# Splitting the gelu's result from PSUM in a mixture-of-experts kernel, with the turned tile copied on ScalarE

## The chip, the cores and the metric

The kernel runs on one core of one Trainium2 chip. The metric is the device time of one execution in microseconds (us). Engines are called by their names: TensorE (PE, its weight loads PEld), VectorE (DVE), ScalarE (ACT), GpSimd (POOL) and SyncE (SP), which issues most of the DMAs.

## The reference

The input is 32 images of 128 channels and 14 x 14 pixels. The first part normalises each pixel over its channels and mixes each pixel over up to five frames of a clip of eight, with softmax weights for each of four heads; the result is added to the input. The second part is a mixture of experts on the 6272 tokens (pixels):

```
logits = xf @ Wr                     # 8 experts
w, idx = top_k(softmax(logits), 2)   # two experts for each token
for each expert e:
    h   = gelu(xf @ W1[e])           # 128 -> 512
    acc = acc + g[:, e] * (h @ W2[e])  # 512 -> 128
out = x + acc
```

All is float32 in the reference.

## The kernel before

The work has three stages. **Stage one** (to about 168 us) goes clip by clip (four clips): pixels are normalised, mixed over the frames, turned to token rows, and routed. For each token and each of its two experts a place in a list of that expert is worked out (`route`, `place`), and GpSimd scatters the token's row there with an indirect DMA of 128 rows (`dispatch`, L314; 98 of them, 24 for each of the first three clips, 26 for the last).

**Stage two** is the expert loop. The lists are cut into 56 tiles of 256 rows, each of one expert; a table in SBUF gives the expert and the first row of every tile. Rows are kept as two float16 halves (high and low part), and so are both weights and the hidden layer, so each product is three float16 matmuls. For tile i:

- SyncE loads its rows into one of eight rooms `xg` (`load`, L252). The room is free once the results of tile i - 8 have been scattered, so the load waits on the semaphore of that scatter. Tiles 0 to 15 hold only rows of the first clips and may be loaded early; for tile 16 and on, all scatters of L314 must have landed too.
- TensorE turns the rows (`turn`, L591, four transposes into one of two PSUM banks `ps_t`), three tiles ahead.
- VectorE copies the turned tile to SBUF (`keep_turned`, L912).
- TensorE multiplies with the first weights (`up`, L602 to L604, twelve matmuls into two of four PSUM banks `ps_h`), two tiles ahead.
- ScalarE applies the gelu (`gelu`, L467), from PSUM into a float32 buffer `hf` in SBUF.
- VectorE splits `hf` (`split`): L916 writes the scaled high half `hhi` in float16, L918 the remainder `hlo`.
- TensorE multiplies with the second weights (`down`, L616 to L618, 24 matmuls).
- ScalarE copies the result to SBUF with the gate as scale (L480, two instructions).
- GpSimd scatters the 256 result rows with two indirect DMAs (`combine`, L340).

There is no scheduler: the order on each engine is the order of the program, written out by hand, and semaphores tie the engines together. The loop on TensorE, ScalarE and VectorE is unrolled by eight; iteration i is

```
PE:  turn(i+3); wait gelu(i); up(i+2); wait split(i); down(i)
ACT: wait split(i); gelu(i+2); wait down(i); two result copies (i)
DVE: wait down(i-1); split(i+1); wait up(i); keep_turned(i+3)
```

On GpSimd the scatters of the last clip (26 of L314) have the result scatters of tiles 0 to 5 between them, one tile after every third; those of the later tiles follow. Ahead of the loop VectorE copies the turned tiles 0 and 1, works out the late part of the table (`late_table`), copies tile 2 and splits tile 0. SyncE writes eight blocks of pad rows once that table is there (L266).

**Stage three** (from about 381 us) reads the scattered results back, adds the two of each token, turns them and adds them to the input.

Of the kernel before, what the change touches and what calls it, by code (L numbers as in the profile page):

```python
# [8 lines left out]
F16 = mybir.dt.float16  # L9
# [3 lines left out]
ALU = mybir.AluOpType  # L13
ACT = mybir.ActivationFunctionType
# [3 lines left out]
CLIPS, T, C, PX = 4, 8, 128, 196  # L18
# [8 lines left out]
E, F, FC = 8, 512, 4  # L27
HIST = J2 + 1
ROW = C + 2
MT, SUB = 256, 2  # L30
REGION = TOK + MT
SLOT_TILES = 2 * TOK // MT + E - 1
UN = 8
ITERS = SLOT_TILES // UN
AHEAD = 3
# [49 lines left out]
def metaformer(nc, x, conv_wT, wr, w1, w2, consts, out):  # L85
    with ExitStack() as ctx:
        def sb(name, shape, dt=F32):
            return ctx.enter_context(nc.sbuf_tensor(name, shape, dt))

        def sem(name):  # L90
            return ctx.enter_context(nc.semaphore(name))
# [29 lines left out]
        zscale = sb("zscale", [C, 1])  # L121
        hscale = sb("hscale", [C, 1])
# [10 lines left out]
        pr = sb("pr", [C, sum(TAPG.values()) * C])  # L133
# [53 lines left out]
        def cells(room, at, n, count):  # L187
            return [room[:, at + r * n:at + (r + 1) * n] for r in range(count)]

        xg = [a.rearrange("p (s w) -> p s w", s=SUB) for a in cells(xa_all[0], 0, SUB * ROW, UN)]  # L190
        hf = cells(pr, 0, FC * MT, 2)
        hhi = [a.bitcast(F16) for a in cells(pr, 2 * FC * MT, FC * MT // 2, 2)]
        hlo = [a.bitcast(F16) for a in cells(pr, 3 * FC * MT, FC * MT // 2, 2)]
        xT = [a.bitcast(F16) for a in cells(pr, 4 * FC * MT, MT, 4)]
        ysb = [a.rearrange("p (s c) -> p s c", s=SUB) for a in cells(pr, 5 * FC * MT, SUB * C, UN)]


        YB = JH * C
# [10 lines left out]
        ps_t = [ps[:, 5 * k, 0:MT].bitcast(F16) for k in range(2)]  # L209
        ps_h = [ps[:, 1 + 2 * k:3 + 2 * k, :] for k in range(2)]  # L210
# [20 lines left out]
        s_T, s_xTc, s_F1, s_gelu = sem("tile_transposed"), sem("tile_halves"), sem("hidden"), sem("gelu")  # L231
        s_hh, s_split, s_F2, s_ye = sem("hidden_hi"), sem("hidden_split"), sem("expert_out"), sem("expert_out_kept")
# [128 lines left out]
        def _(act):  # L361
# [85 lines left out]
            for n in range(CLIPS):  # L447
# [12 lines left out]
                if n == CLIPS - 2:  # L460
                    act.wait_ge(s_wsc, 1)
                    for k, (wf, hi) in enumerate(((w1f, w1hi), (w2f, w2hi))):
                        nc.scalar.activation(hi[:], wf, ACT.Copy, scale=wscale[:, k:k + 1]).then_inc(s_whi, 1)

            def gelu(i, k):
                act.wait_ge(s_F1, i + 1)
                nc.scalar.activation(hf[k].rearrange("p (u f) -> p u f", u=2), ps_h[k], ACT.Gelu,  # L467
                                     scale=zscale[:, 0:1]).then_inc(s_gelu, 1)

            for i in range(2):  # L470
                gelu(i, i)
            with act.Fori(0, ITERS) as it:
                for r in range(UN):
                    i = it * UN + r
                    act.wait_ge(s_split, i + 1)
                    gelu(i + 2, r % 2)
                    act.wait_ge(s_F2, i + 3)
                    act.wait_ge(s_ysc[r], it * (SUB * 16) + 16)
                    for u in range(SUB):
                        ins = nc.scalar.activation(ysb[r][:, u, :], ps_y[r % 2][u], ACT.Copy,  # L480
                                                   scale=xg[r][:, u, C + 1:C + 2])
                    ins.then_inc(s_ye, 1)

        @block.tensor
        def _(pe):
# [94 lines left out]
            def experts(i, count):  # L580

                return nc.values_load_multi_w_load_instructions(
                    table[0:1, ds(i, count)], engines=[mybir.EngineType.PE], min_val=0, max_val=(E - 1) * F,
                    skip_runtime_bounds_check_because="the table holds F times a count of at most E - 1")[1]

            def turn(i, r, it):
                pe.wait_ge(s_xg[r % UN], (it + r // UN) * 16 + 16)
                pe.sem_inc(s_tgo, 1)
                for h in range(2):
                    for u in range(SUB):  # L590
                        ins = nc.tensor.transpose(ps_t[r % 2][:, (h * SUB + u) * C:(h * SUB + u + 1) * C],  # L591
                                                  xg[r % UN][:, u, 0:C].bitcast(F16)[:, h * C:(h + 1) * C], ident16[:])
                ins.then_inc(s_T, 1)
# [11 lines left out]
                ins.then_inc(s_F1, 1)  # L605

            def down(i, r, w):
                pe.wait_ge(s_split, i + 1)
                pe.wait_ge(s_ye, i + 1)
                hi = [w2hi[:, ds(w + c * C, C)] for c in range(FC)]  # L610
                lo = [w2lo[:, ds(w + c * C, C)] for c in range(FC)]
                for u in range(SUB):
                    for c in range(FC):
                        cut = slice(c * MT + u * C, c * MT + (u + 1) * C)
                        hh, hl, dst = hhi[r % 2][:, cut], hlo[r % 2][:, cut], ps_y[r % 2][u]
                        nc.tensor.matmul(dst, hh, hi[c], start=(c == 0), stop=False)  # L616
                        nc.tensor.matmul(dst, hh, lo[c], start=False, stop=False)  # L617
                        ins = nc.tensor.matmul(dst, hl, hi[c], start=False, stop=(c == FC - 1))  # L618
                ins.then_inc(s_F2, 1)
# [12 lines left out]
            with pe.Fori(0, ITERS) as it:  # L632
                w = experts(it * UN, UN + AHEAD - 1)
                for r in range(UN):
                    i = it * UN + r
                    pe.wait_ge(s_xTc, i + 2)
                    turn(i + AHEAD, r + AHEAD, it)
                    pe.wait_ge(s_gelu, i + 1)
                    up(i + 2, r + 2, w[r + 2])
                    down(i, r, w[r])  # L640


            pe.wait_ge(s_ye, 2 + SLOT_TILES)
            pe.wait_ge(s_gelu, SLOT_TILES + 2)
            for h in range(HALVES):
                pe.wait_ge(s_ys, h + 1)
                if h >= 4:
                    pe.wait_ge(s_of, h - 3)
                for j in range(JH):
                    ins = nc.tensor.transpose(ps_o[h % 4][:, j // 4, (j % 4) * P2:(j % 4 + 1) * P2],  # L650
                                              yq[h][0][:, j * C:(j + 1) * C], ident[0:P2, 0:P2])
                ins.then_inc(s_yt, 1)

        @block.vector
        def _(dve):
# [11 lines left out]
            def then(ins):  # L667
                did(ins)
                settle()

            TT, TS, STT, RED = nc.vector.tensor_tensor, nc.vector.tensor_scalar, nc.vector.scalar_tensor_tensor, nc.vector.tensor_reduce
# [181 lines left out]
            def late_table():  # L853

                then(TT(nall[:], carry[:], region0, ALU.subtract))
                count_tiles(nall[:], 0, ALU.is_gt)
                then(TT(skip[:], used[:, 1:E + 1], ntile[:], ALU.subtract))
                then(TS(skip[:], skip[:], float(MT), None, ALU.mult))
                then(TT(ntile[:], ntile[:], used[:, 0:E], ALU.subtract))
                then(TS(moved0[:], used[0:1, 0:1], float(MT), None, ALU.mult))  # L860
                table_part(EARLY, NTAB - EARLY, ntile[:], moved0[:])
                nc.vector.tensor_copy(table[:, 2 * NTAB:], carry[0:1, :]).then_inc(s_tab, 1)
# [44 lines left out]
            weight_rest(1, w2f, w2hi, w2lo)  # L907


            def keep_turned(i, r):  # L910
                dve.wait_ge(s_T, i + 1)
                nc.vector.tensor_copy(xT[r % 4], ps_t[r % 2]).then_inc(s_xTc, 1)  # L912

            def split(i, k):
                dve.wait_ge(s_gelu, i + 1)
                TS(hhi[k], hf[k], hscale[:, 0:1], None, ALU.mult).then_inc(s_hh, 1)  # L916
                dve.wait_ge(s_hh, i + 1)
                STT(out=hlo[k], in0=hf[k], scalar=hscale[:, 0:1], in1=hhi[k],  # L918
                    op0=ALU.mult, op1=ALU.subtract).then_inc(s_split, 1)

            for i in range(AHEAD):
                if i == 2:
                    late_table()
                keep_turned(i, i)
            split(0, 0)
            with dve.Fori(0, ITERS) as it:
                for r in range(UN):
                    i = it * UN + r
                    dve.wait_ge(s_F2, i + 2)
                    split(i + 1, (r + 1) % 2)  # L930
                    dve.wait_ge(s_F1, i + 1)
                    keep_turned(i + AHEAD, r + AHEAD)


            def sums(h):
# [46 lines left out]
```

## Time and profile before

| | |
|---|---|
| runs | 418.0 us median of 3 (417.45 to 418.49) |
| the profiled execution | 418.51 us, its span 416.6 us |
| mean granted clock of TensorE | 0.823 |
| TensorE (matmul) | 296.1 us busy, 71% of the span |
| VectorE | 293.9 us, 71% |
| GpSimd | 253.9 us, 61% |
| ScalarE | 189.9 us, 46% |

The shares are averages over three stages with different limits. All times in the rows below are microseconds from the start of the span, durations included unless marked ns. An idle time in square brackets is that of the engine just before the instruction, with what ended it; "issue" is time in which the engine waited for nothing that the profile shows. A clock of 1.00 is TensorE's full 2.4 GHz, 0.50 the lower level of 1.2 GHz. Times of GpSimd are rough.

### The profile page before, as it was taken

The page shows a single profiled execution, that of the slowest core. Times are in us where ns is not written, and L with a number is a line of the kernel's source. Part 1 is how long each engine was busy: PE and PEld are TensorE (multiplying, and loading weights), DVE is VectorE, ACT ScalarE, POOL GpSimd, SP SyncE. Part 2 cuts the span into 40 slices and gives each one's busy share as a digit, 9 for nine tenths or more (in the row PEclk, how much of TensorE's full clock was granted, in tenths as well). Part 3 has the DMA queues.
Part 4 walks back from the last instruction along what each step waited for, and adds up shares of the span by engine and source line. Part 5 has one row for each costly group of instructions (what it writes and reads, how often), then busy time and mean ns, then how long its engine had stood idle before and what let it go on. Part 6 is the DMA issues. An engine that isn't in the chain of part 4 may idle for free.

```text
span 416.6 us, 9459 instructions
## 1 busy us (share of the span) xinstructions
PE 296.1 (71%) x2960; PEld 271.4 (65%) x2961; DVE 293.9 (71%) x555; ACT 189.9 (46%) x471; POOL 253.9 (61%) x228
## 2 busy tenths in 40 slices
PE   3759977786683550378346399999999999995262
PEld 3649966676673440268235398998989899894151
DVE  0298799999899939898142448787878878784293
ACT  2993365363444653246032236565655656563000
POOL 5000003787787877877777777777777777777000
PEclk9965597596595585599698979999999999999565
DMA  8950000111111151133221223333233222320898
GB/s 264 350 150 1 0 2 13 39 46 46 47 38 46 41 148 38 38 91 105 65 71 57 76 83 96 90 88 90 83 85 89 84 78 85 83 82 1 299 390 237
DMA packets 38916, 39.70 MB, mean 95 GB/s; under 512 B 6048, under 2 KB 31906, under 8 KB 38896
## 3 DMA queue, kind: packets, MB, share of 16 engines
q1 hardware_dynamic: 28624, 21.77, 18.4%
q0 software_dynamic: 7040, 13.10, 9.4%
q10 hardware_dynamic: 3232, 4.59, 3.5%
q8 instruction: 9, 0.15, 0.2%
q14 instruction: 11, 0.09, 0.1%
HBM read 22.08 MB, written 18.27 MB: 97 GB/s over the span
## 4 chain that ended last, share of the span: by engine, by line
PE 40%; DVE 27%; issue 10%; POOL 8%; ACT 5%; DMA 5%; SPq 1%; POOLq 1%; ACTq 0%; DVEq 0%
DVE pr L722 6%; PE ps L524 6%; PE ps L602 5%; PE ps L617 5%; PE ps L618 5%; PE ps L616 5%; PE ps L603 5%; PE ps L604 5%; POOL slot_rows L314 4%; POOL expert_rows L340 4%; PE ps L591 3%; ACT junk L388 2%; DMA w1hi<-expert_rows 2%; DVE xh L761 2%; SPq L289 1%
## 5 line engine op out<-in xcount | busy, mean ns | idle before, releaser
L314 POOL DMA_INDIRECT slot_rows<-rows,idx x98 | 122.9, 1254 | 91.2 <-DVE idx L812 61.7
L340 POOL DMA_INDIRECT expert_rows<-pr,xa x112 | 124.8, 1115 | 38.2 <-issue 32.9
L467 ACT ACTIVATE pr<-ps,zscale 128x1024 f32<-128x1024 f32 x58 | 64.6, 1113 | 96.8 <-PE ps L604 96.8
L616 PE MATMUL ps<-w2hi,pr 128*128 x448 | 79.4, 221 | 0.0
L617 PE MATMUL ps<-w2lo,pr 128*128 x448 | 79.3, 221 | 0.0
L618 PE MATMUL ps<-w2hi,pr 128*128 x448 | 79.3, 221 | 0.0
L916 DVE TENSOR_SCALAR pr<-pr,hscale 128x1024 f16<-128x1024 f32 x57 | 42.9, 753 | 46.9 <-PE ps L618 46.9
L918 DVE SCALAR_TENSOR_TENSOR pr<-pr,hscale 128x1024 f16<-128x1024 f32 x57 | 73.2, 1284 | 2.0
L602 PE MATMUL ps<-pr,w1hi 128*128 128x256 f16 x232 | 65.7, 283 | 0.2 <-DVE pr L912 0.2
L524 PE MATMUL ps<-ident,pr 98*128 98x98 f32 x336 | 59.4, 358 | 8.8 <-DVE pr L743 8.8
L603 PE MATMUL ps<-pr,w1hi 128*128 128x256 f16 x232 | 65.5, 283 | 0.0
L604 PE MATMUL ps<-pr,w1lo 128*128 128x256 f16 x232 | 65.4, 282 | 0.0
L524 PEld LDWEIGHTS ps<-ident,pr 98*128 98x128 f32 x336 | 57.2, 268 | 11.2 <-DVE pr L743 9.6
L591 PE MATMUL ps<-ident,xa 128*128 128x128 f16 x236 | 23.8, 227 | 41.1 <-issue 19.7
L617 PEld LDWEIGHTS ps<-w2lo,pr 128*128 128x128 f16 x448 | 44.3, 99 | 0.9
L616 PEld LDWEIGHTS ps<-w2hi,pr 128*128 128x128 f16 x448 | 44.3, 99 | 0.8
L591 PEld LDWEIGHTS ps<-ident,xa 128*128 128x128 f16 x236 | 16.2, 102 | 43.1 <-issue 43.0
L618 PEld LDWEIGHTS ps<-w2hi,pr 128*128 128x128 f16 x448 | 44.2, 99 | 0.0
L480 ACT ACTIVATE pr<-ps,xa 128x128 f32<-128x128 f32 x112 | 35.0, 364 | 14.9 <-PE ps L618 14.9
L912 DVE COPY pr<-ps 128x512 f16<-128x512 f16 x59 | 24.7, 418 | 16.7 <-PE ps L591 16.7
L722 DVE TENSOR_TENSOR pr<-xa,ex 98x2048 f32<-98x2048 f32 (+4 forms) x20 | 34.0, 1750 | 0.0
L505 PE MATMUL ps<-centre,x_all 128*98 128x148 f32 x128 | 24.3, 350 | 4.7 <-ACT xa L382 4.2
(141 smaller groups left out, 415.8 us busy)
## 6 DMA issues: line engine op xcount, KB each, us to landing
xa<-slot_rows SPq DMA_DIRECT2D x59, 130.0 KB, 2.2
big<-expert_rows SPq DMA_DIRECT2D x9, 448.0 KB, 7.4
x_all<-in_x SPq DMA_DIRECT2D x3, 784.0 KB, 14.2
big<-in_L_ffn_W ACTq DMA_DIRECT2D x1, 2048.0 KB, 13.0
out<-x_all SPq DMA_DIRECT2D x4, 490.0 KB, 7.0
expert_rows<-pr,xa POOLq DMA_INDIRECT x112, 2.3
slot_rows<-rows,idx POOLq DMA_INDIRECT x98
out<-x_all SPq DMA_DIRECT2D x3, 392.0 KB, 9.1
```

What stands on the lines that cost most here:

```text
L314: nc.gpsimd.indirect_dma_start(slot_dram, bass.IndirectOffsetOnAxis(idx[b][:, j, q:q + 1], 0), rows[b][:, j, q, :], None).then_inc(s_sc[b] ...
L340: nc.gpsimd.indirect_dma_start(y_dram, bass.IndirectOffsetOnAxis(xg[r][:, u, C:C + 1].bitcast(U32), 0), ysb[r][:, u, :], None, bounds_chec ...
L467: nc.scalar.activation(hf[k].rearrange("p (u f) -> p u f", u=2), ps_h[k], ACT.Gelu, scale=zscale[:, 0:1]).then_inc(s_gelu, 1)
L524: ins = nc.tensor.matmul(ps_b[j // 4][:, (j % 4) * P1:(j % 4 + 1) * P1], P[k][:, g, :], ident[0:P1, 0:P1], start=False, stop=(last and j % ...
L602: nc.tensor.matmul(dst, hi, xhi, start=True, stop=False)
L603: nc.tensor.matmul(dst, hi, xlo, start=False, stop=False)
L604: ins = nc.tensor.matmul(dst, lo, xhi, start=False, stop=True)
L616: nc.tensor.matmul(dst, hh, hi[c], start=(c == 0), stop=False)
L617: nc.tensor.matmul(dst, hh, lo[c], start=False, stop=False)
L618: ins = nc.tensor.matmul(dst, hl, hi[c], start=False, stop=(c == FC - 1))
L722: return TT(P[k].rearrange("p j (h r) -> p j h r", h=HEADS), xa[n % 2][:, 0:TAPG[k], HK:].rearrange("p j (h r) -> p j h r", h=HEADS), bc(b ...
L918: STT(out=hlo[k], in0=hf[k], scalar=hscale[:, 0:1], in1=hhi[k], op0=ALU.mult, op1=ALU.subtract).then_inc(s_split, 1)
```

## The change

The buffer `hf` goes. The gelu writes its result over its input in the PSUM banks `ps_h`. VectorE's two split instructions read it there, the first as its only tensor, the second together with `hhi` from SBUF. Since those banks are now in use until the split has read them, `up(i+2)` waits for the split of tile i and no longer for its gelu, and `down(i)` has no wait of its own for the split. The copy of the turned tile goes from VectorE to ScalarE, ahead of the gelu in its order. Ahead of the loop VectorE therefore works out the late table without a copy in front of it, and ScalarE copies tiles 0, 1 and 2 between its first two gelus. After the loop TensorE waits for the last split and the last copy as well. The other buffers move together in the room that `hf` leaves. The order in iteration i becomes

```
PE:  turn(i+3); wait split(i); up(i+2); down(i)
ACT: keep_turned(i+3); gelu(i+2); wait down(i); two result copies (i)
DVE: wait down(i-1); split(i+1)
```

```diff
         xg = [a.rearrange("p (s w) -> p s w", s=SUB) for a in cells(xa_all[0], 0, SUB * ROW, UN)]
-        hf = cells(pr, 0, FC * MT, 2)
...
@@ -462,17 +461,22 @@
                     for k, (wf, hi) in enumerate(((w1f, w1hi), (w2f, w2hi))):
                         nc.scalar.activation(hi[:], wf, ACT.Copy, scale=wscale[:, k:k + 1]).then_inc(s_whi, 1)
 
+            def keep_turned(i, r):
+                act.wait_ge(s_T, i + 1)
+                nc.scalar.copy(xT[r % 4], ps_t[r % 2]).then_inc(s_xTc, 1)
+
             def gelu(i, k):
                 act.wait_ge(s_F1, i + 1)
-                nc.scalar.activation(hf[k].rearrange("p (u f) -> p u f", u=2), ps_h[k], ACT.Gelu,
-                                     scale=zscale[:, 0:1]).then_inc(s_gelu, 1)
-
+                nc.scalar.activation(ps_h[k], ps_h[k], ACT.Gelu, scale=zscale[:, 0:1]).then_inc(s_gelu, 1)
+
+            keep_turned(0, 0)
             for i in range(2):
+                keep_turned(i + 1, i + 1)
                 gelu(i, i)
             with act.Fori(0, ITERS) as it:
                 for r in range(UN):
                     i = it * UN + r
-                    act.wait_ge(s_split, i + 1)
+                    keep_turned(i + AHEAD, r + AHEAD)
                     gelu(i + 2, r % 2)
                     act.wait_ge(s_F2, i + 3)
                     act.wait_ge(s_ysc[r], it * (SUB * 16) + 16)
@@ -605,7 +609,6 @@
                 ins.then_inc(s_F1, 1)
 
             def down(i, r, w):
-                pe.wait_ge(s_split, i + 1)
                 pe.wait_ge(s_ye, i + 1)
                 hi = [w2hi[:, ds(w + c * C, C)] for c in range(FC)]
                 lo = [w2lo[:, ds(w + c * C, C)] for c in range(FC)]
@@ -635,13 +638,15 @@
                     i = it * UN + r
                     pe.wait_ge(s_xTc, i + 2)
                     turn(i + AHEAD, r + AHEAD, it)
-                    pe.wait_ge(s_gelu, i + 1)
+                    pe.wait_ge(s_split, i + 1)
                     up(i + 2, r + 2, w[r + 2])
                     down(i, r, w[r])
 
 
             pe.wait_ge(s_ye, 2 + SLOT_TILES)
             pe.wait_ge(s_gelu, SLOT_TILES + 2)
+            pe.wait_ge(s_split, SLOT_TILES + 1)
+            pe.wait_ge(s_xTc, SLOT_TILES + AHEAD)
             for h in range(HALVES):
                 pe.wait_ge(s_ys, h + 1)
                 if h >= 4:
@@ -907,29 +912,21 @@
             weight_rest(1, w2f, w2hi, w2lo)
 
 
-            def keep_turned(i, r):
-                dve.wait_ge(s_T, i + 1)
-                nc.vector.tensor_copy(xT[r % 4], ps_t[r % 2]).then_inc(s_xTc, 1)
-
             def split(i, k):
                 dve.wait_ge(s_gelu, i + 1)
-                TS(hhi[k], hf[k], hscale[:, 0:1], None, ALU.mult).then_inc(s_hh, 1)
+                hi, lo = (a[k].rearrange("p (u f) -> p u f", u=2) for a in (hhi, hlo))
+                TS(hi, ps_h[k], hscale[:, 0:1], None, ALU.mult).then_inc(s_hh, 1)
                 dve.wait_ge(s_hh, i + 1)
-                STT(out=hlo[k], in0=hf[k], scalar=hscale[:, 0:1], in1=hhi[k],
+                STT(out=lo, in0=ps_h[k], scalar=hscale[:, 0:1], in1=hi,
                     op0=ALU.mult, op1=ALU.subtract).then_inc(s_split, 1)
 
-            for i in range(AHEAD):
-                if i == 2:
-                    late_table()
-                keep_turned(i, i)
+            late_table()
             split(0, 0)
             with dve.Fori(0, ITERS) as it:
                 for r in range(UN):
                     i = it * UN + r
                     dve.wait_ge(s_F2, i + 2)
                     split(i + 1, (r + 1) % 2)
-                    dve.wait_ge(s_F1, i + 1)
-                    keep_turned(i + AHEAD, r + AHEAD)
 
 
             def sums(h):
```

## Rows read from the trace of the kernel before

**Rows 1.** Stretches: from:to, us, busy PE, PEld, DVE, ACT, POOL, PEclk, DMA, GB/s

```profile
220.00:240.00 20.00, 9.86 (x115) 8.52 (x114) 6.96 (x8) 5.21 (x9) 15.73 (x15) 0.88 0.23 66
240.00:242.00 2.00, 2.00 (x12) 1.42 (x10) 0.42 (x1) 0.00 (x0) 1.39 (x3) 0.50 0.12 41
300.00:320.00 20.00, 19.22 (x266) 18.07 (x264) 15.87 (x21) 11.19 (x20) 15.03 (x14) 1.00 0.32 91
```

**Rows 2.** Timeline, one tile of the stream, three engines: start us, us, engine, line, operation

```profile
302.25 0.10 PEld L602 LDWEIGHTS ps<-pr,w1hi 128*128 x1
...
302.28 0.62 ACT L480 ACTIVATE pr<-ps,xa 128x128 f32<-128x128 f32 x2 [0.23 <-PE ps L618]
...
302.29 0.75 DVE L916 TENSOR_SCALAR pr<-pr,hscale 128x1024 f16<-128x1024 f32 x1 [0.47 <-PE ps L618]
303.07 1.28 DVE L918 SCALAR_TENSOR_TENSOR pr<-pr,hscale 128x1024 f16<-128x1024 f32 x1
...
303.82 1.11 ACT L467 ACTIVATE pr<-ps,zscale 128x1024 f32<-128x1024 f32 x1 [0.91 <-PE ps L604]
...
304.27 0.42 DVE L912 COPY pr<-ps 128x512 f16<-128x512 f16 x1
...
305.13 0.10 PEld L602 LDWEIGHTS ps<-pr,w1hi 128*128 x1
```

**Rows 3.** Timeline of GpSimd in the same tile

```profile
302.65 1.25 POOL L340 DMA_INDIRECT expert_rows<-pr,xa  x1 [0.31 <-issue]
304.20 1.02 POOL L340 DMA_INDIRECT expert_rows<-pr,xa  x1 [0.30 <-issue]
```

**Rows 4.** Timeline around 142 to 149 us, VectorE and GpSimd

```profile
142.05 4.49 DVE L883 SCALAR_TENSOR_TENSOR w1lo<-big,wscale,w1hi 128x4096 f16<-128x4096 f32 x1
146.45 1.97 DVE L749 TENSOR_TENSOR x_all<-ps,x_all 128x392 f32<-128x392 f32 x4
...
142.96 4.41 POOL L314 DMA_INDIRECT slot_rows<-rows,idx  x1 [0.30 <-issue]
147.67 0.96 POOL L314 DMA_INDIRECT slot_rows<-rows,idx  x1 [0.30 <-issue]
```

**Rows 5.** GpSimd's two lines (min/median/max ns), then their busy us in one stretch, in order

```profile
L314 POOL DMA_INDIRECT slot_rows<-rows,idx x98: 954/963/4412, 68.7 to 235.9; - x98
...
L340 POOL DMA_INDIRECT expert_rows<-pr,xa x112: 983/1018/1689, 198.7 to 383.2; - x112
...
180.10:235.60 55.50, 31.80 (x27) 0.91 0.27 79
...
180.10:235.60 55.50, 12.02 (x12) 0.91 0.27 79
```

**Rows 6.** Timeline: last scatter of tile 5, then the turns of tiles 13 and 14

```profile
234.57 0.99 POOL L340 DMA_INDIRECT expert_rows<-pr,xa  x1 [0.30 <-issue]
...
239.53 0.58 PE L591 MATMUL ps<-ident,xa 128*128 128x128 f16 x4 [3.69 <-issue]
...
245.03 0.60 PE L591 MATMUL ps<-ident,xa 128*128 128x128 f16 x4
```

**Rows 7.** Groups by line and form, reads of PSUM: xcount, busy us, mean ns, idle before

```profile
L945 DVE SCALAR_TENSOR_TENSOR x_all<-ps,yscale,x_all 128x512 f32<-128x512 f32 x7 | 5.2, 746 | 0.7 <-PE ps L650 0.7
...
L382 ACT COPY xa<-ps 98x444 f32<-98x444 f32 x20 | 10.3, 513 | 12.6 <-PE ps L505 12.6
```

**Rows 8.** Timeline of ScalarE and GpSimd: the first kept tile, tile 48 and the last tile

```profile
185.41 0.62 ACT L480 ACTIVATE pr<-ps,xa 128x128 f32<-128x128 f32 x2 [0.49 <-PE ps L618]
...
360.26 0.63 ACT L480 ACTIVATE pr<-ps,xa 128x128 f32<-128x128 f32 x2 [0.32 <-PE ps L618]
...
361.74 1.37 POOL L340 DMA_INDIRECT expert_rows<-pr,xa  x1 [1.33 <-ACT pr L480]
...
380.29 0.62 ACT L480 ACTIVATE pr<-ps,xa 128x128 f32<-128x128 f32 x2 [0.23 <-PE ps L618]
...
381.94 0.98 POOL L340 DMA_INDIRECT expert_rows<-pr,xa  x1 [0.30 <-issue]
```

More of the change, by code:

```diff
@@ L190, in metaformer @@
         xg = [a.rearrange("p (s w) -> p s w", s=SUB) for a in cells(xa_all[0], 0, SUB * ROW, UN)]
-        hf = cells(pr, 0, FC * MT, 2)
[L192 to L195, printed above, removed]
+        hhi = [a.bitcast(F16) for a in cells(pr, 0, FC * MT // 2, 2)]
+        hlo = [a.bitcast(F16) for a in cells(pr, FC * MT, FC * MT // 2, 2)]
+        xT = [a.bitcast(F16) for a in cells(pr, 2 * FC * MT, MT, 4)]
+        ysb = [a.rearrange("p (s c) -> p s c", s=SUB) for a in cells(pr, 3 * FC * MT, SUB * C, UN)]
         YB = JH * C
```

## The prediction

> **What bounds the kernel now.** I first read the stretches [rows 1], then one tile of the expert loop on each engine [rows 2, 3], then GpSimd's own lines [rows 5]. There are two regimes.
>
> Late in the 56-tile loop, as from 300 to 320 us, the tiles form a stream and TensorE is the bound: it is busy 19.22 of 20 us at clock 1.00 [rows 1], and the first layer of one tile begins at 302.25, of the next at 305.13 [rows 2], a period of 2.88 us. VectorE uses 0.75 + 1.28 + 0.42 = 2.45 us of it and waits 0.47 us for TensorE; ScalarE uses 0.62 + 1.11 = 1.73 us [rows 2].
>
> Ahead of the stream TensorE is busy 9.86 of 20 us, while GpSimd is full: 15.73 us busy plus fifteen gaps of 0.30 us between its indirect DMAs make 20.2 us [rows 1, 3]. Its queue holds the last token scatters (L314) and, between them, the result scatters of tiles 0 to 5 (L340). A tile is loaded into the room of the tile eight before it, so tile 13 needs the scatter of tile 5: that one ends at 234.57 + 0.99 = 235.56 us, and TensorE turns tile 13 at 239.53 us [rows 6]. The 3.97 us between are landing, load and hand-offs. From 239.53 on TensorE does not pause for loads again: iterations 10 to 55, 46 tiles, run one behind another. Whatever moves the scatter of tile 5 moves everything behind it.
>
> Why are those DMAs slow? Rows 4 show it in the extreme: a scatter issued during the 4.49 us VectorE operation L883, which reads two tensors from SBUF, takes 4.41 us and ends 0.83 us after it (142.96 + 4.41 = 147.37 against 146.54). The next, issued during the L749 additions, which read one tensor from PSUM and one from SBUF, takes 0.96 us, the usual value of L314 (median 963 ns) [rows 4, 5]. In the loop the same thing happens in small: the scatter at 302.65 is issued within L916 (302.29 to 303.04) and takes 1.25 us, again ending 0.86 us after that operation; the one at 304.20 meets the end of L918 (304.35) and takes 1.02 us [rows 2, 3]. Alone it takes 0.983 us [rows 5]. So both halves of the split hold GpSimd up.
>
> **The change, part by part.** *Split from PSUM (L916, L918).* L918 then reads one operand from PSUM and one from SBUF, the form of L749, and of L945, which takes 746 ns for 512 elements [rows 7]; L918 takes 1.28 us for 1024 [rows 2]. The fixed part is the same: at (1280 - 746) / 512 = 1.04 ns per element it is 746 - 534 = 212 ns. I keep 1.28 us. L916 reads float32 from PSUM with no second tensor, which the trace does not show. Bounds: 0.75 us if it keeps its pace, 1.28 us if it falls to L945's pace per element. I take 1.28, because L945 is the nearest row on PSUM with the same scalar operand; the pair is then 2.59 us with the 0.03 us gap between them [rows 2], against 2.06 us before.
>
> On that step the Trainium skill bears (VectorE: DVE Perf Modes, section "Why PSUM operands drop a tier"): a float32 operand in PSUM cannot use the two-port mode, so it runs at one element per cycle. By it the pair costs 2.59 us, by the row of before 2.06 us, and only by it does the operation also let the shared port go. The same page (section "The TRN2 errata") speaks against the change: reading PSUM is to cost VectorE 62 cycles more per operation, about 65 ns by its 0.96 GHz, an estimate that makes the pair 2.72 us; L945 against L918 shows no such difference [rows 2, 7].
>
> *VectorE's share of a tile* is then 2.59 us and a hand-off of about 0.03 us, 2.62 us, because the copy L912 (0.42 us) leaves it. That fits in 2.88 us with 0.26 us over. Cost on the path: nothing, covered by TensorE.
>
> *Copy of the turned tile on ScalarE.* L382 copies 444 elements from PSUM in 513 ns [rows 7]; scaled to 512 that is 0.59 us. ScalarE's tile becomes 0.62 + 0.59 + 1.11 = 2.32 us. In the queue it stands behind the two result copies and ahead of the gelu: 302.28 + 0.62 + 0.59 is 303.5, with hand-offs 303.6, and the gelu cannot start before the first layer ends, 303.82 [rows 2]. So the gelu is not delayed, and the copy is needed only a tile later. Cost: nothing; without that cover at most 0.59 us a tile.
>
> *Gelu into PSUM.* Same 1024 elements; I take 1.11 us; a few hundredths either way are hidden.
>
> *First layer of tile i+2 waits for the split of tile i* instead of its gelu, as both now live in those banks. Queued behind this wait on TensorE are that first layer, the second layer of tile i and all later tiles; ScalarE's gelu and VectorE's next split wait for them. The loop it closes takes two tiles: first layer to gelu 1.57 us (302.25 to 303.82), gelu 1.11, VectorE 2.62, some 0.1 of hand-offs, 5.4 us against 2 x 2.88 = 5.76 [rows 2]. It fits. The second layer loses its wait for the split, which the earlier one contains.
>
> *Before the loop* the late table moves ahead of the copies and so does not wait for the turned tiles. Tile 0's results are kept at 185.41 + 0.62 = 186.03 us and scattered from 198.7 on [rows 5, 8], a wait of 12.7 us on GpSimd's queue: nothing is gained. The pad writes on SP's queue follow that table and start a little earlier; the tile loads behind them still wait for the scatters. No DMA is added, and none is moved past another.
>
> *GpSimd, the term that counts.* Between 180.1 us (the split starts there) and the end of tile 5's scatter it runs 27 L314 in 31.80 us and 12 L340 in 12.02 us. Unheld they would take 27 x 0.963 = 26.00 and 12 x 0.983 = 11.80 us [rows 5]: 5.80 + 0.22 = 6.0 us are holds. With neither half of the split reading two SBUF tensors, I take all of it as gone. TensorE's stream then begins 6.0 us earlier and has the same length.
>
> *The end.* The last tile's results are kept at 380.29 + 0.62 = 380.91 us, and its first scatter is issued at 381.94, since GpSimd was a tile's work behind [rows 8]. At 2 x (0.983 + 0.30) = 2.57 us a tile against 2.88 it catches up. What then remains is the wait's own latency: at least some tenths, at most the 0.85 us of tile 48, where GpSimd did wait (360.89 to 361.74) [rows 8]. The gain lies between 0.2 and 0.8 us; I take 0.5.
>
> Sum: the profiled execution took 418.5 us (span 416.6 and 1.9 around it); 418.5 - 6.0 - 0.5 = 412.0. The median of the runs shown is 418.0, half a microsecond below that execution, so the forecast for a median is 411.5 us.
>
> **Rivals.**
> *The holds stay.* If L916 keeps its fast form on PSUM, or the operand left in SBUF (the high half, the scalar) is enough to hold GpSimd, the 6.0 us largely remain, or the longer L916 holds longer. For it: L916 did hold in its present form. Against: L749 with its one SBUF operand left a scatter at 0.96 us [rows 4]. I price it at a gain of 1.0 us: 417.0. It is the case in which the change does not do what the sum rests on.
>
> *TensorE also loses a slow tile.* Iteration 10 lasts 5.50 us (239.53 to 245.03) and not 2.88, its clock being 0.50 in 240 to 242 after 3.69 us of idleness [rows 1, 6]. Shorter pauses could leave it at full clock; but tile 14 cannot be loaded before one L314 and two L340 more, 1.26 + 2.57 = 3.83 us, so at most 5.50 - 3.83 = 1.7 us are to be had: 409.8.
>
> *A little is given back*: VectorE at 2.95 us a tile would cost 46 x 0.07 = 3.2 us: 414.7.
>
> *VectorE becomes the bound* (the slower side). Its place is the stream, its price 46 tiles x (pair + 0.03 - 2.88). The gain is eaten at 2.88 + 6.5 / 46 = 3.02 us, that is when each operation takes 1.48 us and not 1.28. At 1.53 us each, 3.12 us a tile, it costs 11.0: 422.5. For it: L916 on PSUM has no row, and ScalarE writes and TensorE fills neighbouring banks meanwhile. Against: L945 at 746 ns.
>
> **How the numbers follow.** Forecast 0.58 (410.5 to 412.5), slow tile saved as well 0.14, a little given back 0.09, holds stay 0.11, VectorE bound 0.08. A measurement of this kernel tells about 0.3% (1.25 us) from no change. Faster: 0.58 + 0.14 + 0.09 and 0.01 of the holds, 0.82; within: 0.10; slower: 0.08. The range 409.3 to 415.2 takes in the first three and leaves out the last two.
>
> **What would show it.** Right: L314 and L340 at 0.96 to 0.99 us in the loop, without the alternation of 1.25 and 1.02; the first period of 2.88 us some 6 us earlier; L916 near 1.28 us, the ScalarE copy near 0.6; GpSimd waiting for ScalarE on most tiles. Wrong: scatters still of 1.25 us (the holds stay), or a period above 2.88 us with VectorE never waiting.

## The result, and the profile after

The changed kernel takes 411.96 us in the median of four runs (410.49 to 413.31); the kernel before, on the same chips, 418.25 (417.45 to 419.10). The ratio is 0.985, 95% interval 0.981 to 0.989. The profiled execution took 412.50 us with a span of 410.6, against 418.51 and 416.6.

First the groups of instructions by line and form (the lines moved: L918 and L920 are the two halves of the split, L470 the gelu, L466 the copy of the turned tile):

```profile
L920 DVE SCALAR_TENSOR_TENSOR pr<-ps,hscale,pr 128x1024 f16<-128x1024 f32 x57 | 73.2, 1284 | 2.0
L918 DVE TENSOR_SCALAR pr<-ps,hscale 128x1024 f16<-128x1024 f32 x57 | 73.2, 1284 | 46.5 <-PE ps L621 45.1 <-ACT ps L470 1.3
...
L470 ACT ACTIVATE ps<-ps,zscale 128x1024 f32<-128x1024 f32 x58 | 63.1, 1088 | 34.5 <-PE ps L608 34.1 <-issue 0.4
...
L466 ACT COPY pr<-ps 128x512 f16<-128x512 f16 x59 | 34.4, 585 | 24.0 <-PE ps L595 24.0
```

Both halves now read PSUM and take 1284 ns; the first took 0.75 us, the second 1.28 us before [rows 2]. The gelu into PSUM takes 1088 ns (1.11 us before), the copy 585 ns on ScalarE (0.42 us on VectorE). One tile of the stream, as a timeline of VectorE, ScalarE and GpSimd:

```profile
293.07 1.28 DVE L918 TENSOR_SCALAR pr<-ps,hscale 128x1024 f16<-128x1024 f32 x1 [0.27 <-PE ps L621]
294.39 1.28 DVE L920 SCALAR_TENSOR_TENSOR pr<-ps,hscale,pr 128x1024 f16<-128x1024 f32 x1
295.95 1.28 DVE L918 TENSOR_SCALAR pr<-ps,hscale 128x1024 f16<-128x1024 f32 x1 [0.27 <-PE ps L621]
...
293.07 0.62 ACT L484 ACTIVATE pr<-ps,xa 128x128 f32<-128x128 f32 x2 [0.25 <-PE ps L621]
293.59 0.58 ACT L466 COPY pr<-ps 128x512 f16<-128x512 f16 x1
294.61 1.09 ACT L470 ACTIVATE ps<-ps,zscale 128x1024 f32<-128x1024 f32 x1 [0.43 <-PE ps L608]
...
292.96 0.98 POOL L339 DMA_INDIRECT expert_rows<-pr,xa  x1 [0.30 <-issue]
294.66 0.98 POOL L339 DMA_INDIRECT expert_rows<-pr,xa  x1 [0.71 <-issue]
```

The period is 2.88 us as before (293.07 to 295.95), and VectorE still waits 0.27 us of it for TensorE. ScalarE's copy ends at 294.17, ahead of the gelu at 294.61. GpSimd's two scatters both take 0.98 us, and before the second pair it pauses 0.71 us and not 0.30, where it took 1.25 and 1.02 us without a longer pause before [rows 3]. The profile names no releaser for this pause. That GpSimd now waits for work follows from the times: a pair takes 2 x (0.98 + 0.30) = 2.56 us, and a tile 2.88.

GpSimd's two lines over the whole run, token scatters (L313) and result scatters (L339), min/median/max in ns:

```profile
L313 POOL DMA_INDIRECT slot_rows<-rows,idx x98: 954/958/4412, 69.2 to 230.2; - x98
...
L339 POOL DMA_INDIRECT expert_rows<-pr,xa x112: 980/983/1003, 195.6 to 377.0; - x112
```

The maximum of the result scatters fell from 1689 to 1003 ns [rows 5]. That of the token scatters is unchanged: 4412 ns belongs to stage one, which the change does not touch. The busy time of the two lines in the stretch from the first of the 39 scatters to the end of tile 5's:

```profile
180.40:229.90 49.50, 25.88 (x27) 0.86 0.31 88
...
180.40:229.90 49.50, 11.95 (x12) 0.86 0.31 88
```

25.88 and 11.95 us for the same 27 and 12 instructions, where it was 31.80 and 12.02 [rows 5]: 6.0 us less. Last, the timeline of the hand-over to the stream, and of the end:

```profile
228.88 0.99 POOL L339 DMA_INDIRECT expert_rows<-pr,xa  x1 [0.30 <-issue]
...
234.11 0.38 PE L595 MATMUL ps<-ident,xa 128*128 128x128 f16 x4 [3.42 <-issue]
...
238.66 0.39 PE L595 MATMUL ps<-ident,xa 128*128 128x128 f16 x4
...
374.28 0.62 ACT L484 ACTIVATE pr<-ps,xa 128x128 f32<-128x128 f32 x2 [0.25 <-PE ps L621]
...
375.76 0.98 POOL L339 DMA_INDIRECT expert_rows<-pr,xa  x1 [0.60 <-issue]
```

Tile 5's scatter ends at 229.87 (235.56 before), tile 13 is turned at 234.11 (239.53), tile 14 at 238.66 (245.03) [rows 6], the last tile's results are kept at 374.90 (380.91), and its first scatter is issued at 375.76 (381.94) [rows 8].

The 6.0 us between the spans of the two profiled executions add up as follows. GpSimd's first scatter came 0.52 us later (68.67 and 69.19), since stage one differed a little. The holds from the first scatter of the program to tile 5's, counted as time above 0.963 us (token scatters) or 0.985 us (result scatters) an instruction, fell from 28.8 to 22.5 us. So tile 5 was 5.7 us earlier. The way from there to the turn of tile 13 took 4.24 us and not 3.97; iteration 10 took 4.55 and not 5.50; the stream gave back 0.36 us, and the end gained 0.17. Up to the last tile's first scatter that makes 6.2 us (381.94 and 375.76); what follows it took 0.2 us longer.

### The profile page after: what moved, and what is told of

It is laid out like the page before. It is cut to its first block, busy times and chain, and to the rows that moved or that the text cites. A ratio compares the mean times of both kernels' runs of the same rounds, so it can differ in the third digit from the quotient of the medians.

```text
span 410.6 us, 9376 instructions
## 1 busy us (share of the span) xinstructions
PE 297.5 (72%) x2960; PEld 273.0 (66%) x2961; DVE 303.6 (74%) x496; ACT 218.1 (53%) x530; POOL 233.1 (57%) x228
## 4 chain that ended last, share of the span: by engine, by line
PE 40%; DVE 28%; issue 10%; POOL 7%; DMA 6%; ACT 5%; SPq 2%; POOLq 0%; ACTq 0%; DVEq 0%
DVE pr L727 6%; PE ps L606 5%; PE ps L528 5%; PE ps L608 5%; PE ps L607 5%; PE ps L619 5%; PE ps L621 5%; PE ps L620 5%; POOL expert_rows L339 4%; POOL slot_rows L313 3%; PE ps L595 3%; DMA w1lo<-expert_rows 3%; ACT junk L387 2%; DVE xh L766 2%; SPq L288 2%
## 5 line engine op out<-in xcount | busy, mean ns | idle before, releaser
L313 POOL DMA_INDIRECT slot_rows<-rows,idx x98 | 116.8, 1192 | 91.8 <-DVE idx L817 62.2
L339 POOL DMA_INDIRECT expert_rows<-pr,xa x112 | 110.2, 984 | 52.3 <-issue 42.1
L918 DVE TENSOR_SCALAR pr<-ps,hscale 128x1024 f16<-128x1024 f32 x57 | 73.2, 1284 | 46.5 <-PE ps L621 45.1
L470 ACT ACTIVATE ps<-ps,zscale 128x1024 f32<-128x1024 f32 x58 | 63.1, 1088 | 34.5 <-PE ps L608 34.1
L619 PE MATMUL ps<-w2hi,pr 128*128 x448 | 80.8, 223 | 0.0
L621 PE MATMUL ps<-w2hi,pr 128*128 x448 | 80.6, 223 | 0.0
L920 DVE SCALAR_TENSOR_TENSOR pr<-ps,hscale,pr 128x1024 f16<-128x1024 f32 x57 | 73.2, 1284 | 2.0
L528 PE MATMUL ps<-ident,pr 98*128 98x98 f32 x336 | 56.9, 348 | 7.3 <-DVE pr L748 7.3
L528 PEld LDWEIGHTS ps<-ident,pr 98*128 98x128 f32 x336 | 54.7, 258 | 9.9 <-DVE pr L748 8.3
L466 ACT COPY pr<-ps 128x512 f16<-128x512 f16 x59 | 34.4, 585 | 24.0 <-PE ps L595 24.0
L484 ACT ACTIVATE pr<-ps,xa 128x128 f32<-128x128 f32 x112 | 35.0, 363 | 17.6 <-PE ps L621 17.4
L542 PE MATMUL ps<-centre,x_all 128*128 128x136 f32 x98 | 21.2, 396 | 12.9 <-DVE x_all L754 12.6
```

Source lines behind the costliest of these rows:

```text
L313: nc.gpsimd.indirect_dma_start(slot_dram, bass.IndirectOffsetOnAxis(idx[b][:, j, q:q + 1], 0), rows[b][:, j, q, :], None).then_inc(s_sc[b] ...
L339: nc.gpsimd.indirect_dma_start(y_dram, bass.IndirectOffsetOnAxis(xg[r][:, u, C:C + 1].bitcast(U32), 0), ysb[r][:, u, :], None, bounds_chec ...
L470: nc.scalar.activation(ps_h[k], ps_h[k], ACT.Gelu, scale=zscale[:, 0:1]).then_inc(s_gelu, 1)
L528: ins = nc.tensor.matmul(ps_b[j // 4][:, (j % 4) * P1:(j % 4 + 1) * P1], P[k][:, g, :], ident[0:P1, 0:P1], start=False, stop=(last and j % ...
L918: TS(hi, ps_h[k], hscale[:, 0:1], None, ALU.mult).then_inc(s_hh, 1)
L920: STT(out=lo, in0=ps_h[k], scalar=hscale[:, 0:1], in1=hi, op0=ALU.mult, op1=ALU.subtract).then_inc(s_split, 1)
```

## The experiments

All times are medians of runs on the chip; each kernel ran beside the kernel before.

**The copy moved alone.** The split still goes through `hf` in SBUF; only the copy and the late table move.

```diff
--- kernel before
-            def keep_turned(i, r):
-                dve.wait_ge(s_T, i + 1)
-                nc.vector.tensor_copy(xT[r % 4], ps_t[r % 2]).then_inc(s_xTc, 1)
+            def keep_turned(i, r):
+                act.wait_ge(s_T, i + 1)
+                nc.scalar.copy(xT[r % 4], ps_t[r % 2]).then_inc(s_xTc, 1)
...
+                    keep_turned(i + AHEAD, r + AHEAD)
                     act.wait_ge(s_split, i + 1)
                     gelu(i + 2, r % 2)
...
```

> Kernel of before with one part of the change alone: the turned tile is copied on ScalarE and the late table stands first on VectorE; gelu and split go through SBUF as before. Holds theory (VectorE operations with two SBUF operands or two ports hold up GpSimd's indirect DMAs, and GpSimd paces the loop): no gain, 417 to 419 us, the DMAs in the loop still alternate between 1.25 and 1.0 us, and tile 5's scatter ends within 1 us of before (235.6). Rival (the time came from taking 0.42 us a tile off VectorE, or from the earlier late table): 412 us.

Measured: 417.69 us against 417.49, ratio 1.001 (0.999 to 1.003). Timeline of GpSimd and VectorE in the stream (in this kernel L920 and L922 are the halves of the split):

```profile
302.16 1.25 POOL L340 DMA_INDIRECT expert_rows<-pr,xa  x1 [0.30 <-issue]
303.71 1.02 POOL L340 DMA_INDIRECT expert_rows<-pr,xa  x1 [0.30 <-issue]
...
301.80 0.75 DVE L920 TENSOR_SCALAR pr<-pr,hscale 128x1024 f16<-128x1024 f32 x1 [0.80 <-PE ps L625]
302.59 1.28 DVE L922 SCALAR_TENSOR_TENSOR pr<-pr,hscale 128x1024 f16<-128x1024 f32 x1
```

VectorE is relieved, as it is in the changed kernel, and the alternation of 1.25 and 1.02 us stays. So relief of VectorE and the earlier table are worth nothing here, and the rival falls. One number missed: in the profiled execution tile 5's scatter ended at 233.16, 2.4 us before 235.56 and not within 1 us of it. There the holds were 4.8 us in the 39 scatters instead of 6.0, and 1.7 us less ahead of them. This execution took 415.55 us, the lowest of ten and 2.1 below their median, so its trace is not the usual case; the median shows no gain.

**One long operation, its operand in SBUF or in PSUM.** Two kernels with the same extra work on VectorE between the late table and the first split; its output is not used.

```diff
--- changed kernel
             late_table()
...
+            STT(out=side, in0=part(w1f), scalar=hscale[:, 0:1], in1=part(w2f), op0=ALU.mult, op1=ALU.subtract)
             split(0, 0)
```

The second kernel has `in0=ps[:, 6:7, 0:272].to_broadcast([C, 15, 272])` in its place.

> Changed kernel plus one extra VectorE operation of 4080 elements (about 4.5 us) between the late table and the first split, both of its tensors in SBUF; its output is not used. Holds theory: one GpSimd scatter is held for about 3.5 us (row of some 4.4 us), everything behind it moves by that: 415 to 416 us. Rival (VectorE's own time is what counts): the same, so only the comparison with the next run tells.

> As the run before, with the same number of elements and the same length, but one of the two tensors read from PSUM. Holds theory: no scatter is held, no row of L313 above 1.05 us around it, and since the first tiles' results wait some 9 us for GpSimd, the time stays that of the changed kernel: 411.5 to 412.5 us. Rival (VectorE's time counts): slower by the same as the run before, 415 to 416 us.

Measured: 416.96 us with the SBUF operand, 412.57 with the PSUM operand, against 417.49 for the kernel before on that chip (ratios 0.998, 0.995 to 1.000, and 0.989, 0.985 to 0.993). Timeline of the kernel with SBUF, VectorE and GpSimd:

```profile
179.14 4.45 DVE L927 SCALAR_TENSOR_TENSOR xa<-big,hscale 128x4080 f16<-128x4080 f32 x1
...
179.17 5.26 POOL L313 DMA_INDIRECT slot_rows<-rows,idx  x1 [0.30 <-issue]
184.73 0.96 POOL L313 DMA_INDIRECT slot_rows<-rows,idx  x1 [0.30 <-issue]
```

and of the kernel with PSUM:

```profile
179.52 4.45 DVE L927 SCALAR_TENSOR_TENSOR xa<-ps,hscale,big 128x4080 f16<-128x4080 f32 x1
...
179.54 0.96 POOL L313 DMA_INDIRECT slot_rows<-rows,idx  x1 [0.30 <-issue]
180.80 0.96 POOL L313 DMA_INDIRECT slot_rows<-rows,idx  x1 [0.30 <-issue]
```

The operation takes 4.45 us in both. Beside the first, one scatter takes 5.26 us, 4.3 more than alone, and ends 0.84 us after it; beside the second the scatters take 0.96. The difference of the medians is 416.96 - 412.57 = 4.4 us. VectorE's time itself costs nothing there that shows: tile 5's scatter ends at 230.21 us in the second kernel, at 229.87 in the changed one. Where its operands lie does cost. The hold was over the 3.5 us expected, because the scatter was issued 0.03 us after the operation began and so was held through all of it; so the first kernel missed its 415 to 416 us by 1.0, and the second lies 0.1 above 412.5. One pair of executions shows less than the medians: in the first, tile 5's scatter ends at 232.88, only 2.7 us after the second's, because its scatters ahead of the long operation were held 1.6 us less.

**The same cause in another place.** The two operations L888 that make the low halves of the weights in stage one and hold a scatter for 4.4 us each are cut into four.

```diff
--- changed kernel
-                STT(out=lo[:], in0=wf, scalar=wscale[:, k:k + 1], in1=hi[:],
-                    op0=ALU.mult, op1=ALU.subtract).then_inc(s_wlo, 1)
+                n = E * F // 4
+                for p in range(4):
+                    cut = slice(p * n, (p + 1) * n)
+                    ins = STT(out=lo[:, cut], in0=wf[:, cut], scalar=wscale[:, k:k + 1], in1=hi[:, cut],
+                              op0=ALU.mult, op1=ALU.subtract)
+                ins.then_inc(s_wlo, 1)
```

> Changed kernel, the two long VectorE operations that make the low halves of the weights (4096 elements, two SBUF tensors, 4.48 us) cut into four pieces of 1024 each; VectorE's time grows by about 1.2 us in all. Holds theory, carried to another place: each of the two 4.4 us scatters of GpSimd falls to below 1.6 us, some 6 us in all, GpSimd still runs without a pause: 405 to 407 us. Rival (GpSimd's pace ahead of the loop is not what bounds; only the loop's own operations mattered): 412 to 413 us.

Measured: 407.81 us against 417.49, ratio 0.977 (0.974 to 0.981). Timeline of VectorE and GpSimd:

```profile
143.98 4.94 DVE L891 SCALAR_TENSOR_TENSOR w1lo<-big,wscale,w1hi 128x1024 f16<-128x1024 f32 x4
...
170.44 4.87 DVE L891 SCALAR_TENSOR_TENSOR w2lo<-big,wscale,w2hi 128x1024 f16<-128x1024 f32 x4
...
143.62 0.96 POOL L313 DMA_INDIRECT slot_rows<-rows,idx  x1 [0.30 <-issue]
144.89 1.21 POOL L313 DMA_INDIRECT slot_rows<-rows,idx  x1 [0.30 <-issue]
146.40 0.96 POOL L313 DMA_INDIRECT slot_rows<-rows,idx  x1 [0.30 <-issue]
147.66 0.96 POOL L313 DMA_INDIRECT slot_rows<-rows,idx  x1 [0.31 <-issue]
```

VectorE needs 4.94 us for the first four pieces where it needed 4.49, and the scatters beside them take 0.96 to 1.21 us where one took 4.41 [rows 4]. Under the second four one still takes 2.02 us. The first of the four scatters is 0.36 us old when the first piece starts, and is not stretched; the second ends 0.8 us after the first piece; the last two are issued about where one piece gives way to the next (the pieces start 1.2 us apart, from 144.0 to 147.6) and run on beside the next. That a held scatter gets through between two pieces in this way is read from these rows alone. Tile 5's scatter ends at 224.88 us, 5.0 us before the changed kernel's, and the span is 4.8 us shorter (405.8 and 410.6). The median lies 0.8 us above the expected 405 to 407 us, and well below the rival's 412 to 413.

**The copy back on VectorE.** The changed kernel with `keep_turned` and its place as in the kernel before; gelu and split stay in PSUM.

```diff
--- changed kernel
                     dve.wait_ge(s_F2, i + 2)
                     split(i + 1, (r + 1) % 2)
+                    dve.wait_ge(s_F1, i + 1)
+                    keep_turned(i + AHEAD, r + AHEAD)
...
```

> Changed kernel with the copy of the turned tile (and its place around the late table) back on VectorE; gelu and split stay in PSUM. Holds theory: the gain ahead of the stream stays (tile 5's scatter ends near 230 us, DMAs at 0.96 to 0.99 us), but VectorE now needs 1.28 + 1.28 + 0.34 and hand-offs, some 2.97 us a tile against TensorE's 2.88, so VectorE becomes the bound of the stream: period about 2.95 to 3.0 us, 46 tiles times 0.09 less what the pause each eight tiles takes up: 413 to 416 us. Rival (the place of the copy is nothing): 412 us with a period of 2.88.

Measured: 416.18 us against 418.56, ratio 0.995 (0.993 to 0.998), 0.2 us above the expected range. Tile 5's scatter ends at 230.15 us, so the gain ahead of the stream is there, and some 4 us of it are lost in the stream: from the turn of tile 14 to the first scatter of the last tile it takes 141.0 us (237.81 to 378.82), the changed kernel 137.1 (238.66 to 375.76). Timeline of VectorE in the stream (L915 and L917 the split, L910 the copy):

```profile
309.71 1.28 DVE L915 TENSOR_SCALAR pr<-ps,hscale 128x1024 f16<-128x1024 f32 x1
311.03 1.28 DVE L917 SCALAR_TENSOR_TENSOR pr<-ps,hscale,pr 128x1024 f16<-128x1024 f32 x1
312.23 0.41 DVE L910 COPY pr<-ps 128x512 f16<-128x512 f16 x1
312.76 1.28 DVE L915 TENSOR_SCALAR pr<-ps,hscale 128x1024 f16<-128x1024 f32 x1
314.09 1.28 DVE L917 SCALAR_TENSOR_TENSOR pr<-ps,hscale,pr 128x1024 f16<-128x1024 f32 x1
315.29 0.41 DVE L910 COPY pr<-ps 128x512 f16<-128x512 f16 x1
315.64 1.28 DVE L915 TENSOR_SCALAR pr<-ps,hscale 128x1024 f16<-128x1024 f32 x1
```

No idle time stands before any of these rows. From 309.71 to 312.76 a tile takes 3.05 us, from there to 315.64 2.88; the two alternate through the stream, 2.97 us in the mean, with 4.2 us where the unrolled loop turns. At 46 tiles times 0.09 that is 4.1 us. This is the rival in which VectorE becomes the bound; the move of the copy to ScalarE is what keeps it away.

**Which half of the split held.** ScalarE copies the gelu's result to SBUF as well, and one half of the split reads that copy. The first kernel has

```diff
--- changed kernel
...
+                nc.scalar.copy(hf[k], ps_h[k]).then_inc(s_hf, 1)
...
-                TS(hi, ps_h[k], hscale[:, 0:1], None, ALU.mult).then_inc(s_hh, 1)
+                TS(hi, hf[k], hscale[:, 0:1], None, ALU.mult).then_inc(s_hh, 1)
```

and the second has `in0=hf[k]` in the other half instead.

> Changed kernel in which ScalarE also copies the gelu's result to SBUF, and only the first half of the split (one tensor) reads that copy; the second reads PSUM. ScalarE is given 1.1 us more a tile and must bound the stream (some 3.5 us a tile, about 440 us), so only the stretch ahead of the stream is read: if the one-tensor operation, back at 0.75 us, holds GpSimd, some of the 27 + 12 DMAs to tile 5's scatter are longer than 1.05 us, 1.5 to 4 us in all; if only two SBUF tensors hold, none.

> The mirror of the run before: only the second half of the split reads the copy in SBUF (two SBUF tensors), the first reads PSUM. Time again about 440 us from ScalarE. If two SBUF tensors hold GpSimd, some of the same 39 DMAs are longer than 1.05 us, 2 to 6 us in all, each ending about 0.85 us after the operation; if only the two-port form holds, none.

One execution each, 423.95 and 436.35 us. The expected 440 us was too high: ScalarE's four steps overlap more than was assumed: in the first kernel they take 0.63, 0.60, 1.10 and 1.01 us, and the usual period is 3.04 us, with about 3.3 at every third tile; in the second the period alternates between 3.04 and 3.55. What counts here is the stretch ahead of the stream. With the first half in SBUF, 6 of the 39 scatters are longer than 1.05 us, and the holds in the 39 are 2.1 us in all; with the second half, 10 are, and the holds are 6.9 us, a little over the 2 to 6 expected. In the changed kernel none is longer than 1.05 us. So both halves hold, the one with two SBUF tensors longer. Timeline of the first, GpSimd and VectorE (L922 is the first half):

```profile
299.13 0.98 POOL L341 DMA_INDIRECT expert_rows<-pr,xa  x1 [0.31 <-issue]
300.99 0.98 POOL L341 DMA_INDIRECT expert_rows<-pr,xa  x1 [0.88 <-issue]
302.27 1.25 POOL L341 DMA_INDIRECT expert_rows<-pr,xa  x1 [0.30 <-issue]
...
299.60 1.02 DVE L922 TENSOR_SCALAR pr<-pr,hscale 128x1024 f16<-128x1024 f32 x1 [0.96 <-ACT pr L474]
...
302.64 0.75 DVE L922 TENSOR_SCALAR pr<-pr,hscale 128x1024 f16<-128x1024 f32 x1 [0.70 <-ACT pr L474]
```

and of the second (L924 is the second half):

```profile
202.91 1.28 DVE L924 SCALAR_TENSOR_TENSOR pr<-pr,hscale 128x1024 f16<-128x1024 f32 x1
...
203.09 1.94 POOL L315 DMA_INDIRECT slot_rows<-rows,idx  x1 [0.30 <-issue]
```

In the second the scatter issued at 203.09 ends at 205.03, 0.84 us after the operation (204.19).

**The products of stage one in halves**, on top of the weights in four pieces.

```diff
--- kernel with the weights in four pieces
-                return TT(P[k].rearrange("p j (h r) -> p j h r", h=HEADS),
...
+                half = TAPG[k] // 2
+                for a, b in ((0, half), (half, TAPG[k])):
+                    ins = TT(P[k][:, a:b, :].rearrange("p j (h r) -> p j h r", h=HEADS),
...
+                return ins
```

> The kernel with the weights in four pieces, and the five products of each clip in stage one (two SBUF tensors, 1.2 to 2.3 us) cut in halves as well; VectorE gains some 2.6 us of fixed time ahead of the last clip's indices. Holds theory: scatters of 2.95 and 2.2 us fall to about 1.5, 4 to 5 us off GpSimd's queue, until GpSimd catches up with the indices of the last clip: 402 to 405 us. Rival (stage one's VectorE time bounds): 408 to 411 us.

Measured: 406.31 us against 418.56, ratio 0.972 (0.967 to 0.976). It is the lowest ratio of the study, but the interval overlaps that of the weights in four pieces (0.974 to 0.981), so a gain over that kernel is not clear, and the time is above the expected 402 to 405 us. Timeline of VectorE and GpSimd over the eight pieces of one group of products:

```profile
81.92 7.03 DVE L729 TENSOR_TENSOR pr<-xa,ex 98x1024 f32<-98x1024 f32 x8
...
82.24 1.72 POOL L313 DMA_INDIRECT slot_rows<-rows,idx  x1 [0.30 <-issue]
84.27 1.83 POOL L313 DMA_INDIRECT slot_rows<-rows,idx  x1 [0.30 <-issue]
86.40 1.30 POOL L313 DMA_INDIRECT slot_rows<-rows,idx  x1 [0.30 <-issue]
88.01 1.04 POOL L313 DMA_INDIRECT slot_rows<-rows,idx  x1 [0.31 <-issue]
89.35 1.69 POOL L313 DMA_INDIRECT slot_rows<-rows,idx  x1 [0.30 <-issue]
```

The holds up to tile 5's scatter fell by 2.1 us only (17.4 to 15.3): eight pieces in 7.03 us stand end to end, and the four scatters beside them (81.92 to 88.95) are still held 0.1 to 0.9 us each. The fifth row falls in the next operation, of 1.23 us, which was not cut. In the changed kernel three scatters of 2.80, 1.63 and 2.23 us stand beside the same products, uncut. 0.4 us more went to a later first index, and 0.5 us to GpSimd waiting for tile 0's result, a new wait. The rival (stage one's VectorE time) was not what stopped it: behind its first scatter GpSimd never waited for VectorE.

## Why the prediction was right

**GpSimd's holds** were the term that counted: 6.0 us forecast, 6.0 us gone (31.80 to 25.88 and 12.02 to 11.95). That the holds cause the delay is shown by the pair with the long operation, and by the pieces; that the moved copy and the earlier table bring no gain, by the copy moved alone. The gelu into PSUM and the later wait of the first layer were not run by themselves.

**The price of the split** was right: 1284 ns for the half that had no row, the end of the range that the row of another operation on PSUM gave. Here the Trainium skill (VectorE: DVE Perf Modes, section "Why PSUM operands drop a tier") and the trace agree. The 62 cycles more for an operand in PSUM, by the same page of the Trainium skill (section "The TRN2 errata"), do not show: the second half takes 1284 ns from PSUM and took the same from SBUF. The prediction read that already from L945 and L918, but two rows of different length give one slope and one fixed part, and cannot show that the fixed part is the same for both; the run after the change does.

**VectorE's and ScalarE's tiles** fitted as worked out: 0.27 us over on VectorE where 0.26 was forecast, and a copy of 585 ns where 0.59 was.

**The stream** was forecast to keep its length. Its period did, but the tile at each turn of the unrolled loop grew: from one start of the split to the next it takes 4.05 to 4.15 us, five times, and took 3.97 to 4.01. The five come to 0.57 us more, which is enough for the 0.36 that the stream gave back. With the copy moved alone four of the five turns take 4.01 to 4.02 us (the first 4.25), so the moved copy alone does not explain it; why it grew was not tried.

**The end** was mis-sized: it gained 0.17 us and not 0.5. The lag of the last scatter fell from 1.03 to 0.86 us, the far end of the stated bounds; tile 48 had shown it as 0.85 [rows 8].

**The slow tile** went partly with the rest, as the rival had it: iteration 10 took 4.55 us and not 5.50. TensorE's granted clock in it was 0.62 in the mean (234.11 to 238.66 us); before, it was 0.50 (239.53 to 245.03). That this gain belongs to the shorter holds is not shown, and the other traces speak against it: the same iteration takes 4.29 us with the copy moved alone, where the holds stay, and between 3.26 and 4.54 us in the seven other kernels, 4.44 in the one whose second half reads SBUF and holds again.

**The rivals.** Holds that stay: none was left in the loop. VectorE as the bound: it does come about, at 2.97 us a tile, once the copy is left on VectorE, so the margin of 0.26 us was real and narrow.

**Of the signs named,** GpSimd waiting for ScalarE on most tiles is not what the profile names: it puts 10.2 of the 52.3 us of idle time before L339 down to ScalarE's kept results, seven times, and the rest to "issue".

**Luck.** Forecast and measurement of the profiled execution (412.0 and 412.50 us) lie closer than their parts. What the sum put at nothing came to 0.95 us gained in iteration 10 and 0.3 in holds ahead of the 39 scatters, against 0.52 lost at the first scatter, 0.27 at the hand-over, 0.36 in the stream and 0.2 behind the last tile. These nearly cancel; the 6.0 us of holds do not depend on them.

## What to carry to other kernels

When GpSimd issues indirect DMAs without a pause, read the length of each beside what VectorE runs at that time: one that takes longer than alone and ends a fixed time after a VectorE operation (here 0.84 us) was held by it. Moving one operand to PSUM, even if VectorE gets slower by it (0.75 to 1.28 us here), or cutting a long operation into pieces of about the length of one DMA, freed the queue here in part or whole; pieces that follow one another without a gap still held the scatters beside them by up to 0.9 us. Before such a move, add up what VectorE then needs a tile; here a copy had to go to ScalarE to make room.

## What had not been expected of the hardware

VectorE is held too. In the kernel whose first half reads SBUF, 20 of its 57 first halves take 1.01 to 1.04 us and not 0.75, as the one at 299.60. Each of the 20 starts 0.46 to 0.49 us after a scatter was issued that is still running. A half that starts 0.15 to 0.43 us after the issue takes its 0.75 us, and there the scatter is stretched and ends 0.11 to 0.13 us behind it, as at 302.27 (303.52 against 303.39). So here it went by how old the scatter was which of the two gave way, and not only by which was issued first. And a long two-tensor operation does not stretch every scatter beside it: beside four pieces of 1.28 us, four scatters ran at 0.96 to 1.21 us.
